# Attention: the rows of a slot loaded a second time, and the first load four slots ahead

### What is the reference?

```python
s_n, v_n = _equiv_layernorm(s, v, gamma_s, beta_s, gamma_v)
msg_s = (s_n @ Ws_src)[src] + (s_n @ Ws_dst)[dst]
msg_v = einsum('ncx,cd->ndx', v_n, Wv_src)[src] + einsum('ncx,cd->ndx', v_n, Wv_dst)[dst]
y0, y1 = (rsh[:, 0], rsh[:, 1:4])
w1 = rbf @ W_rbf
m1_s, m1_v = _cg_tp(msg_s, msg_v, y0, y1, *split(w1))      # first product
a = leaky_relu((m1_s @ W_alpha).reshape(e, H, AS_))
a = sum(a * alpha_dot, axis=-1)                             # logits
...
val_s = m1_s @ Ws_val
val_v = einsum('ecx,cd->edx', m1_v, Wv_val) * sigmoid(val_s @ Wg)   # gates
m2_s, m2_v = _cg_tp(sigmoid(val_s), val_v, y0, y1, w2_ss, w2_sv, w2_vs, w2_vv0, w2_vv1)
hs, hv = m2_s @ Ws_vlin, einsum('ecx,cd->edx', m2_v, Wv_vlin)       # values
```

### What does the change do?

A second set of four buffers, `late`, is loaded with the same rows, two slots ahead. The gates, ScalarE's scaling by `y0` for the second product and the key beside the logits read `late`; the gathers, the turned rows, `feat`'s scaling and the first product read `pay`. The load of `pay` is issued four slots ahead in place of three, and waits for the last reader of the first kind.

```diff
+        late = [sb(f"late{b}", [P, G, WD]) for b in range(4)]
...
             def load(j):
+                past(sp, product_steps, j - 4, PRODUCT)
+                settle(sp, passed)
+                past(sp, w_made, j - 4)
+                settle(sp, passed)
+                past(sp, scaled_made, j - 4, G)
+                sp.dma_start(pay[j.mod(4)][:, :, :].rearrange("p g w -> p (g w)"), slot(loads, sp, j)
+                             ).then_inc(pay_in[j.mod(4)], 16)
+
+            def load_late(j):
                 past(sp, m2_steps, j - 4, M2)
                 settle(sp, passed)
                 past(sp, logit_steps, j - 4, LOGIT)
                 settle(sp, passed)
+                past(sp, gate_scaled, j - 4, G)
+                settle(sp, passed)
                 past(sp, vec_scaled, j - 4, G)
-                sp.dma_start(pay[j.mod(4)][:, :, :].rearrange("p g w -> p (g w)"), slot(loads, sp, j)
-                             ).then_inc(pay_in[j.mod(4)], 16)
+                sp.dma_start(late[j.mod(4)][:, :, :].rearrange("p g w -> p (g w)"), slot(loads, sp, j)
+                             ).then_inc(late_in[j.mod(4)], 16)
...
             def step(j):
-                if (j + 3).real():
-                    load(j + 3)
+                if (j + 4).real():
+                    load(j + 4)
+                if (j + 2).real():
+                    load_late(j + 2)
                 if (j - 1).real():
                     store(j - 1)
...
                 past(act, taken, j, 3)
+                loaded_late(act, j)
                 for g in range(G):
-                    act.activation(m2[b][:, g, 0:CS], sig[b][:, g, 0:CS], ACT.Copy, scale=y0_of(j, g)
+                    act.activation(m2[b][:, g, 0:CS], sig[b][:, g, 0:CS], ACT.Copy, scale=y0_of(late, j, g)
...
-                    act.activation(scaled[b][:, g, :], feat[b][:, g, :], ACT.Copy, scale=y0_of(j, g)
+                    act.activation(scaled[b][:, g, :], feat[b][:, g, :], ACT.Copy, scale=y0_of(pay, j, g)
...
-                lg.did(dve.tensor_copy(logit[b][:, :, 4], pay[j.mod(4)][:, :, 31]))
+                lg.did(dve.tensor_copy(logit[b][:, :, 4], late[j.mod(4)][:, :, 31]))
```

More of the change, by code:

```diff
@@ L1270, in attention_edges @@
         pay_in = [signal(f"att_pay_in{b}") for b in range(4)]
+        late_in = [signal(f"att_late_in{b}") for b in range(4)]
         gathered = [signal(f"att_gathered{b}") for b in range(2)]
@@ L1289, in attention_edges @@
         logits = d.logit.rearrange("(j p g) w -> j p (g w)", p=P, g=G)
-        y_of = lambda j: pay[j.mod(4)][:, :, 3:6]
-        y0_of = lambda j, g: pay[j.mod(4)][:, g, 2:3]
+        y_of = lambda kept, j: kept[j.mod(4)][:, :, 3:6]
+        y0_of = lambda kept, j, g: kept[j.mod(4)][:, g, 2:3]
         block = ctx.enter_context(nc.Block())
@@ L1299, in loaded, with loaded_late @@
             eng.wait_ge(pay_in[j.mod(4)], Turn(j.n // 4 * 4, j.r).times(4, 16))
+        def loaded_late(eng, j):
+            eng.wait_ge(late_in[j.mod(4)], Turn(j.n // 4 * 4, j.r).times(4, 16))
         def fetched(eng, j):
@@ L1322, in step @@
             def step(j):
-                if (j + 3).real():
-                    load(j + 3)
+                if (j + 4).real():
+                    load(j + 4)
+                if (j + 2).real():
+                    load_late(j + 2)
                 if (j - 1).real():
                     store(j - 1)
-            turns(sp, step, 3, 1)
+            turns(sp, step, 4, 1)
             for b in range(2):
@@ L1384, in scale_vectors @@
                     to = m2[b][:, g, 96:].rearrange("p (i c) -> p i c", i=3)[:, :, CS:CS + CV]
-                    act.activation(to, vv[b][:, g, :, :], ACT.Copy, scale=y0_of(j, g)).then_inc(vec_scaled, 1)
+                    act.activation(to, vv[b][:, g, :, :], ACT.Copy, scale=y0_of(late, j, g)).then_inc(vec_scaled, 1)
             def copy_value(j):
@@ L1520, in _, with outer @@
         def _(dve):
-            def outer(st, pairs, v, j):
-                return st.did(dve.tensor_tensor(pairs, spread(v, 2, 3), spread(y_of(j), 3, 96), ALU.mult))
+            def outer(st, pairs, v, kept, j):
+                return st.did(dve.tensor_tensor(pairs, spread(v, 2, 3), spread(y_of(kept, j), 3, 96), ALU.mult))
             def of_pair(pairs, b, a):
@@ L1544, in product @@
                 w = w_ps
-                at1 = outer(st, pairs, feat[b][:, :, CS:], j)
+                at1 = outer(st, pairs, feat[b][:, :, CS:], pay, j)
                 past(dve, w_made, j)
@@ L1571, in finish @@
                 past(dve, vec_scaled, j - 2, G)
-                gt.then(dve.tensor_tensor(spread_a[b][:, :, :, :], spread(vec_a[b][:, :, :], 2, 3), spread(y_of(j), 3, CV),
+                loaded_late(dve, j)
+                gt.then(dve.tensor_tensor(spread_a[b][:, :, :, :], spread(vec_a[b][:, :, :], 2, 3), spread(y_of(late, j), 3, CV),
                                           ALU.mult))
@@ L1585, in finish @@
                 vec = m[:, :, 96:].rearrange("p g (i c) -> p g i c", i=3)
-                at1 = outer(st, pairs, vv[b][:, :, :, :].rearrange("p g i c -> p g (i c)"), j)
+                at1 = outer(st, pairs, vv[b][:, :, :, :].rearrange("p g i c -> p g (i c)"), late, j)
                 lg.wait(lg.n)
@@ L1600, in finish @@
                 st.did(dve.tensor_tensor(m[:, :, CS:96], sum2b[b][:, :, :], of_pair(pairs, 2, 2), ALU.add))
-                st.did(dve.tensor_tensor(vec[:, :, :, 0:CS], spread(sig[b][:, :, 0:CS], 2, 3), spread(y_of(j), 3, CS),
+                st.did(dve.tensor_tensor(vec[:, :, :, 0:CS], spread(sig[b][:, :, 0:CS], 2, 3), spread(y_of(late, j), 3, CS),
                                          ALU.mult))
```

### What did one profiled run look like?

One profiled execution on the slowest core, in us unless ns is written; L12 is line 12 of the kernel. 1 busy time (PEld: TensorE's weight loads), 2 busy tenths in 40 slices (PEclk: granted clock), 3 DMA queues, 4 the chain that ended last, 5 costly groups with the idle time before them and its releaser, 6 DMA issues. The chain is left out here.

```text
span 6562.6 us, 117365 instructions
## 1 busy us (share of the span) xinstructions
PE 5229.3 (80%) x27459; PEld 3862.6 (59%) x27459; DVE 4656.9 (71%) x14945; ACT 2850.6 (43%) x9291; POOL 3786.2 (58%) x3603
## 2 busy tenths in 40 slices
PE   2776666649999888887799999999989847688887
PEld 1544444435555655555577778877777746555555
DVE  5866666637889579996566766666666667779995
ACT  0111111118989533333456656656556512233332
POOL 0177777756777367773455655555555323267773
PEclk9999999999999889998789988888888866699998
DMA  5133333325555434443222222222222334344444
GB/s 194 45 91 96 89 97 90 95 68 123 133 131 134 85 101 112 112 112 72 64 63 69 71 64 66 66 64 67 65 68 66 51 96 122 98 99 112 112 112 79
DMA packets 542917, 598.97 MB, mean 91 GB/s; under 512 B 248934, under 2 KB 439174, under 8 KB 540534
## 3 DMA queue, kind: packets, MB, share of 16 engines
q0 software_dynamic: 160448, 249.58, 18.7%
q1 hardware_dynamic: 382390, 348.45, 17.5%
HBM read 408.31 MB, written 197.97 MB: 92 GB/s over the span
## 5 line engine op out<-in xcount | busy, mean ns | idle before, releaser
L647 POOL DMA_INDIRECT l_nodes<-table,l_pay x1536 | 1524.6, 993 | 737.8 <-issue 403.4
L735 PE MATMUL pair<-l_msg,l_hot 128*128 128x384 f32 (+1 forms) x3072 | 1205.2, 537 | 180.9 <-DVE l_msg L805 159.1
L671 ACT ACTIVATE l_scaled<-l_nodes,l_pay 128x160 f32<-128x160 f32 x2560 | 858.2, 415 | 902.8 <-DMA l_nodes<-table,l_pay 653.5
L1342 POOL DMA_INDIRECT att_there<-table2s,att_pay x512 | 533.6, 1042 | 836.6 <-DMA att_pay<-sorted_d 701.4
L735 PEld LDWEIGHTS pair<-l_msg,l_hot 128*128 128x128 f32 x3072 | 576.3, 198 | 611.6 <-issue 424.3
L1342 POOL DMA_INDIRECT att_here<-table2d,att_pay x512 | 622.1, 1215 | 156.0 <-issue 156.0
L442 PE MATMUL pair<-now,place_hot_t 26*128 26x128 f32 x1664 | 658.2, 497 | 0.0
L422 ACT ACTIVATE now<-pair 26x128 f32<-26x128 f32 x832 | 221.4, 266 | 895.3 <-PE pair L440 894.0
L523 POOL DMA_INDIRECT sorted_s<-place_pay,sorted_row x416 | 413.1, 993 | 310.8 <-issue 310.8
L523 POOL DMA_INDIRECT sorted_d<-place_pay,sorted_row x416 | 479.4, 1152 | 126.7 <-issue 126.7
L1496 PE MATMUL pair<-w_second_v,att_m_t 128*128 128x32 f32 x3072 | 505.8, 307 | 0.0
(11 more groups left out here) (342 smaller groups left out, 12581.2 us busy)
## 6 DMA issues: line engine op xcount, KB each, us to landing
krow<-keyrow SPq DMA_DIRECT2D x104, 512.0 KB, 5.9
agg<-l_acc SPq DMA_DIRECT2D x256, 192.0 KB, 2.3
value<-att_value SPq DMA_DIRECT2D x128, 320.0 KB
sum_value<-value SPq DMA_DIRECT2D x128, 320.0 KB
agg<-l_acc SPq DMA_DIRECT2D x128, 240.0 KB, 2.2
l_nodes<-table,l_pay POOLq DMA_INDIRECT x1536
sorted_s<-fill SPq DMA_DIRECT2D x8, 2208.0 KB
l_pay<-sorted_s SPq DMA_DIRECT2D x128, 138.0 KB
```

Of the source, the lines that this page charges most:

```text
L647: pool.indirect_dma_start(out=nodes[b][:, g, :], out_offset=None, in_=table, in_offset=bass.IndirectOffsetOnAxis(ap=pay[b][:, g, 1:2].bitc ...
L671: act.activation(scaled[j.mod(2)][:, g, i, :], nodes[b][:, g, :], ACT.Copy, scale=y).then_inc(scaled_made, 1)
L735: mm = pe.matmul(sum_ps[j.mod(2)], hot[j.mod(2)][:, g, :], msg[j.mod(2)][:, g, :], start=(g == 0), stop=(g == G - 1))
L1342: pool.indirect_dma_start(out=rows[:, g, :], out_offset=None, in_=table, in_offset=bass.IndirectOffsetOnAxis(ap=pay[j.mod(4)][:, g, at:at ...
```

### How long did it take before?

| | |
|---|---|
| time, median of 3 runs | 6622.54 us (6615.01 to 6645.05) |
| the profiled execution | 6564.77 us, span 6562.6 us, mean granted TensorE clock 0.909 |
| busy share of the span: PE, VectorE, ScalarE, GpSimd | 80%, 71%, 43%, 58% |
| attention stage, first load to last VectorE instruction that reads `pay` | 3157.0 to 5242.8 us |
| GpSimd's idle time in this stage before a gather, until a load of `pay` | 701.4 us in 120 waits |
| VectorE's idle time before `feat`, until a gather landed | 417.6 us in 117 waits |

### Did it help?

The edit saved 5.9% of the run time.

The kernel after takes 6234.0 us (median, 6226.37 to 6245.56) against 6621.31 us of before (6615.01 to 6645.05): ratio 0.941, 95% interval 0.9383 to 0.9438. The profiled executions took 6564.77 us before and 6237.28 us after, so the traces hold 327 of the 387 us; the execution profiled before was 57 us shorter than the median, and where the other 60 us lie no trace shows.

A forecast was written before the change was run, and what follows sets the result against it. The prediction took TensorE's queue to bound the attention stage; 68 us from its stall at the second mix, with lasting new waits set against a possible clock rise, became about 80 us in all: 6540 us, range 6410 to 6625.

The forecast's parts named there:

- TensorE's queue sets the pace, VectorE and GpSimd have slack: Attention stage: TensorE bounds it, busy 273.7 of 300 us, against 202.2 us on VectorE and 166.6 us on GpSimd.
- The load can land nearly a slot earlier, and GpSimd's wait for it all but goes: Load of the rows: freed from the end of the gates, it should nearly remove GpSimd's 102.1 us wait in 327 us.
- VectorE's wait for gathers counts little, since it will wait for the gates' input instead: VectorE in the attention stage: little of its 55.0 us wait for gathers in 327 us counts, since it has slack.
- Some stalls will be replaced by waits between TensorE and ScalarE: Attention stage: some stalls removed would come back as lasting waits between TensorE and ScalarE; no size given.
- TensorE's stall goes through the copies queued on ScalarE behind feat: ScalarE's queue: copies TensorE needs stand behind ScalarE's wait for feat, 22.6 us in 327 us.
- The direct stall is worth 68 us: TensorE's stall at the second mix: 10.6 us in 327, or 3.2%, taken as 68 us over the 2086 us stage.
- The clock may rise, up to 200 us more, left out of the 80: TensorE's clock in the attention stage: if stalls cause the low stretches, up to 200 us more would go.
- A denser TensorE is granted a lower clock, 6655 us: Attention stage, strongest counter-case: clock 0.85 in place of 0.89 costs some 98 us against 68 gained, about 6655 us.

### Why the prediction failed

The forecast was 6540 us, some 80 us faster, in a range of 6410 to 6625; the kernel took 6234.0 us, 387 us faster (327 us in the traces). The main cause of the gain: gathers that end early take away TensorE's idle time at the second mix, 107.8 us in 59 waits, and with it the drops of its clock to half, which cost another 220.8 us. The attention stage shrank from 2085.8 to 1760.8 us while the mean granted clock rose from 0.87 to 0.98.

- **TensorE's queue sets the pace, VectorE and GpSimd have slack.** Right. A slot takes 13.45 us after, with TensorE busy in 282.9 of 300 us. Unused matmuls of 2.34 us a slot, put into TensorE's queue with the loads as late as before, made the slot 15.78 us, the sum of the two.
- **The load can land nearly a slot earlier, and GpSimd's wait for it all but goes.** Right in the main: in the slots looked at, the first gather came 12.37 us after the issue of its load in place of 3.70, so the load had 8.7 us more, two thirds of a slot, and GpSimd's wait went from 102.1 us in 327 to none listed. That the time of the load does it, and not the second set of buffers, was shown by keeping both loads and issuing the early one as late as before: 0.998 of the time before, so the 128 further transfers cost nothing that can be seen either.
- **VectorE's wait for gathers counts little, since it will wait for the gates' input instead.** Half right. VectorE's idle time did not set the pace: with the unused matmuls it still waited 36.5 us in 327 for gathers, and the slot was as long as TensorE's work. But one wait did not take the place of the other: over the stage the wait for gathers fell from 417.6 to 55.1 us, and the wait for the gates' input only rose from 316.7 to 364.6.
- **Some stalls will be replaced by waits between TensorE and ScalarE.** Hardly: TensorE's wait for ScalarE at the first mix went from 46.7 to 51.1 us.
- **TensorE's stall goes through the copies queued on ScalarE behind feat.** Right as the first path. With the scaling moved behind the copies, and the loads issued behind the same events as before, the waits at the second mix went and the kernel took 0.9724 of its time. A second path then showed, through VectorE's late product, with 49.6 us of waits besides the one while the stage fills.
- **The direct stall is worth 68 us.** Too small. The term took only the waits for which the profile named no releaser, in one stretch of 327 us. Waits at the same instruction put down to ScalarE's copy are the same stall, since both went when ScalarE's scaling was moved: 73.5 + 34.3 = 107.8 us over the stage.
- **The clock may rise, up to 200 us more, left out of the 80.** This is the step that failed. The forecast had seen the sign, the same radial product taking 3.33 us in one slot and 1.76 in the next, but put the term down as a possibility, with no working for the 200, and left it out of the sum. It was the larger term: TensorE's busy time for the same matmuls fell from 1861.0 to 1640.2 us, by 220.8, and with the 107.8 us of waits that makes the 325.0 us but for 4. Two runs show the cause. Filler matmuls where TensorE stood idle, with late gathers, brought the clock to 0.97. Idle time of TensorE put back into the kernel after by extra work on ScalarE, 92.0 us in 60 waits, brought it to 0.81 and the stage to 2200.3 us, 439.5 us more.
- **A denser TensorE is granted a lower clock, 6655 us.** The opposite was seen: the clock was 1.00 from 3300 to 4850 us after, and 0.97 with 20% more matmuls in the stage.

What stays open is the size for one stall: with idle time put back, waits of some 1.5 us cost 439.5 / 60 = 7.3 us each in the mean, in the kernel before 325.0 / 59 = 5.5 us. Not every such wait was followed by a drop: with idle time put back, the one of 1.52 us that ended at 4007 us was followed by two radial products of 1.76 us each.

### What carries over to other kernels?

Where the same matmul takes two lengths in turn, and the granted clock of a busy stage stands between its two levels, look for the short waits of TensorE ahead of the slow stretches, and price them at several times their length: here 107.8 us of them were worth 325 us, and 92.0 us put back cost 439.5. Follow such a wait back through the queues that work in order: the late data need not be what TensorE waits for, it is enough that a reader of the late data stands ahead of TensorE's copies on another engine. Filling the gap with matmuls that nobody reads held the clock up here (0.97), but took its own time and gave 0.6% of the kernel; taking away the cause of the wait gave 5.9%.

### What was not expected of the hardware?

A TensorE that was busy for about nine tenths of the stage (1861.0 of 2085.8 us) lost its full clock again and again after single waits, 1.8 us long in the mean (107.8 us in 59). In the stretch looked at closely the clock went 1.00, then 0.50 over 9 us, then 0.97 over the next 21. Waits of at most 0.8 us, 126 of them at the first mix of the kernel after, left it at 1.00 from 3300 to 4850 us.

The gathers of the kernel after, started earlier and off the path, are slower in sum: the 512 of the first kind took 820.0 us on GpSimd in place of 533.6, with the longest 3.98 us in place of 2.13; the 512 of the second kind took 560.6 us in place of 622.1. GpSimd's busy time in the stage grew from 1155.7 to 1380.6 us. It had the time, so the stage did not feel it; what holds them up was not tried.
